# Starting the third stage five ticks earlier beside the second, in a four-stage kernel of graph and expert layers

**Profiler page.** One profiled execution on the slowest core, in us unless ns is written; L12 is line 12 of the kernel. 1 busy time (PEld: TensorE's weight loads), 2 busy tenths in 40 slices (PEclk: granted clock), 3 DMA queues, 4 the chain that ended last, 5 costly groups with the idle time before them and its releaser, 6 DMA issues.

```text
span 766.5 us, 20177 instructions
## 1 busy us (share of the span) xinstructions
PE 667.5 (87%) x4984; PEld 612.1 (80%) x4984; DVE 534.3 (70%) x2681; ACT 526.8 (69%) x1262; POOL 543.6 (71%) x790
## 2 busy tenths in 40 slices
PE   4999997999598897973788599999999999999991
PEld 3888887799466686872466499999999999999991
DVE  4777765177889938998598679855555555677774
ACT  2566676689567788564788467677777777777770
POOL 6999987267689745369666767677777777777761
PEclk9999998899899989886899689999999999999996
DMA  6897640575057625320692123233333222466565
GB/s 183 282 285 214 201 151 29 152 220 161 21 132 181 196 70 151 94 70 18 152 255 81 47 77 81 77 88 86 86 87 85 82 81 76 144 188 202 160 179 159
DMA packets 112653, 101.28 MB, mean 132 GB/s; under 512 B 13566, under 2 KB 95107, under 8 KB 112552
## 3 DMA queue, kind: packets, MB, share of 16 engines
q1 hardware_dynamic: 103016, 82.25, 38.8%
q0 software_dynamic: 8672, 17.08, 6.5%
q10 hardware_dynamic: 864, 0.79, 0.3%
HBM read 62.51 MB, written 38.46 MB: 132 GB/s over the span
## 4 chain that ended last, share of the span: by engine, by line
PE 56%; DVE 15%; POOL 13%; issue 6%; ACT 4%; DMA 3%; SPq 2%; ACTq 0%; POOLq 0%; DVEq 0%
PE PS L1622 23%; PE PS L1605 12%; PE PS L1513 5%; PE PS L1525 4%; POOL q L553 3%; POOL xx L566 3%; PE PS L1583 2%; POOL rstd L571 2%; PE PS L1612 2%; DVE AJ L1234 2%; PE PS L1563 2%; DMA out<-th 1%; POOL slots_dram L606 1%; DVE AJ L1247 1%; PE PS L1571 1%
## 5 line engine op out<-in xcount | busy, mean ns | idle before, releaser
L606 POOL DMA_INDIRECT slots_dram<-rows_sb,slot_i x128 | 126.9, 991 | 38.4 <-issue 34.4
L1348 DVE TENSOR_TENSOR xb<-PS,W2b 128x384 f32<-128x384 f32 x142 | 79.0, 556 | 90.4 <-ACT W2b L840 88.1
L1605 PE MATMUL PS<-w2T,xb 128*128 (+1 forms) x852 | 119.5, 276 | 3.5 <-DVE xb L1348 3.4
L1605 PEld LDWEIGHTS PS<-w2T,xb 128*128 128x128 f32 (+1 forms) x852 | 106.8, 192 | 5.2 <-issue 4.8
L1622 PE MATMUL PS<-W2b,yb 128*128 128x128 f32 x852 | 108.0, 277 | 1.2 <-ACT yb L847 1.2
L1622 PE MATMUL PS<-W2b,xbeta 128*128 128x128 f32 x852 | 107.8, 277 | 0.0
L840 ACT ACTIVATE W2b<-PS 128x384 f32<-128x384 f32 x142 | 69.6, 490 | 55.3 <-PE PS L1622 54.2
L1622 PEld LDWEIGHTS PS<-W2b,yb 128*128 128x128 f32 x852 | 102.1, 194 | 1.4 <-issue 1.4
L1622 PEld LDWEIGHTS PS<-W2b,xbeta 128*128 128x128 f32 x852 | 102.1, 194 | 0.0
L651 POOL DMA_INDIRECT y_dram<-b2b,scatter_i x64 | 63.5, 991 | 21.2 <-issue 9.1
L1525 PEld LDWEIGHTS PS<-W2b,gT 128*128 128x128 f32 x512 | 63.7, 197 | 7.2 <-issue 4.6
(11 more groups left out here) (282 smaller groups left out, 1649.9 us busy)
## 6 DMA issues: line engine op xcount, KB each, us to landing
W2b<-slots_dram SPq DMA_DIRECT2D x142, 66.0 KB
AJ<-in_adj SPq DMA_DIRECT2D x32, 256.0 KB, 3.2
adjT_dram<-AT SPq DMA_DIRECT2D x32, 256.0 KB, 3.2
W1b<-in_L_ffn_W SPq DMA_DIRECT2D x64, 128.0 KB, 2.2
W2b<-in_L_ffn_W SPq DMA_DIRECT2D x64, 128.0 KB, 2.4
AT<-adjT_dram SPq DMA_DIRECT2D x32, 256.0 KB, 3.2
xx<-y_dram SPq DMA_DIRECT2D x52, 128.0 KB
X<-in_x SPq DMA_DIRECT2D x32, 128.0 KB, 3.9
```

The lines of the kernel that those rows point to most:

```text
L606: gp.indirect_dma_start(slots_dram, bass.IndirectOffsetOnAxis(ap=slot_i[:, j, k:k + 1].bitcast(mybir.dt.uint32), axis=0), rows_sb[:, j], N ...
L1348: dve.tensor_tensor(hhT[:, v % 2], ps[3 + v % 2][:, 0:HC * P], sg[:, v % 2], ALU.mult).then_inc(e_hh, 1)
L1605: last = pe.matmul(ps[6 + v % 2][:, 0:D], hhT[0:h, v % 2, c * P:(c + 1) * P], w2T[0:h, bass.ds(e_of, 1), c].rearrange("p o d -> p (o d)"), ...
```

**Timings so far.**

| what | value |
|---|---|
| median of three runs | 765.15 us (764.7 to 770.19) |
| profiled execution: time, span | 768.27 us, 766.5 us |
| PE busy | 667.5 us (87%) |
| DVE busy | 534.3 us (70%) |
| ACT busy | 526.8 us (69%) |
| POOL busy | 543.6 us (71%) |
| chain that ended last, by engine | PE 56%, DVE 15%, POOL 13%, issue 6%, ACT 4%, DMA 3% |
| lines of that chain | L1622 23%, L1605 12% (fourth stage), L1513 5%, L1525 4% (second), L1583 2%, L1563 2% (third) |

**Computes.**

```python
def reference(x, adj, ...):
    x = x + _L0_gnn_ref(_layernorm(x), adj, ...)   # graph convolution: adj @ h, relu
    x = x + _L0_ffn_ref(_layernorm(x), ...)        # 2 of 8 experts for each sample: gelu(x W1 + b1) W2 + b2, then a layer norm
    x = x + _L1_gnn_ref(_layernorm(x), ...)        # gate * (adj @ x theta, degree-normed) + (1 - gate) * x W_h, elu
    x = x + _L1_ffn_ref(_layernorm(x), ...)        # 2 of 8 experts for each token: (silu(x w1) * x w3) w2
    return x
```

**Patch.** The third stage of each half starts five ticks (OVER) sooner, so that its first five ticks lie beside the last five in which the second stage takes new samples; the second half follows, and the number of ticks falls from 82 to 72. For the two ticks (ALONE) in which both stages make products, the second stage's hidden products use banks 2 and 3 alone and the third stage's products banks 4 and 5 alone, each with a buffer depth of one; the first product with the adjacency of each half goes to bank 7. Waits are added for that. The first half's routing is spread over nine ticks, its ranks are taken after that tick's other work on PE, and the tile table is made at the third tick from the end. Dispatches of the first 16 token tiles are spread over 21 ticks in place of 27.

```diff
@@ -341,12 +341,14 @@
 
         M_Z, M_ZT, M_P, M_PR, M_HOM, M_O, M_X3, M_ST3, M_Z3, M_Z3T, M_LG, M_LGC = 1, 2, 3, 4, 5, 6, 7, LAG_ST3, 9, 10, 11, 12
         LAG4 = M_LGC
-        START2 = (0, 2 * HB + M_X3 - 1)
-        START3 = (START2[0] + HB, START2[1] + HB)
+        OVER = 5
+        ALONE = OVER - M_P
+        START2 = (0, 2 * HB - OVER + M_X3 - 1)
+        START3 = (START2[0] + HB - OVER, START2[1] + HB - OVER)
         TICKS = START3[1] + HB + LAG4
         ROUTING = START3[0] + HB + LAG4 - 1
-        ROUTED = ROUTING + 6
-        DISPATCHED = TICKS - 6
+        ROUTED = ROUTING + 9
+        DISPATCHED = TICKS - 4
 
         def within(n, lag, half):
 
@@ -355,6 +357,16 @@
         def nth(n, lag, half):
 
             return half * NQ + n - lag - half * HB
+
+        def h_bank(n, k):
+            return ps[2 + (n % 2 * K if n % HB < HB - ALONE else 0) + k]
+
+        def p_banks(m):
+            first = 4 if m % HB < ALONE else 2 + 2 * (m % 2)
+            return PS[:, first:first + 2]
+
+        def hom_bank(m):
+            return ps[7 if m % HB == 0 else 6]
 
         def over_halves(ffn0, gnn1, t):
             for half in range(BLOCKS):
@@ -766,7 +778,7 @@
                     for k in range(K):
                         act.wait_ge(f_h, n * K + k + 1)
                         for c in range(FC):
-                            act.activation(gT[:, n % 2, k, c], ps[2 + n % 2 * K + k][:, c * S:(c + 1) * S], ACT.Gelu, bias=b1s[:, n, k, c:c + 1]).then_inc(f_g, 1)
+                            act.activation(gT[:, n % 2, k, c], h_bank(n, k)[:, c * S:(c + 1) * S], ACT.Gelu, bias=b1s[:, n, k, c:c + 1]).then_inc(f_g, 1)
 
             def route_exp(b):
                 act.wait_ge(q_sub, b + 1)
@@ -781,7 +793,7 @@
                     act.activation(ee[:, m % 2], mn[:, m % 2], ACT.Exp).then_inc(c_exp, 1)
                 m = n - M_PR
                 if within(n, M_PR, half):
-                    pp = PS[:, 2 + 2 * (m % 2):4 + 2 * (m % 2)]
+                    pp = p_banks(m)
                     act.wait_ge(c_p, m + 1)
                     reused(act, c_hom, m, 2)
                     reused(act, c_o, m, 3, per=3)
@@ -1231,7 +1243,7 @@
                     dve.wait_ge(c_hom, m + 1)
                     dve.wait_ge(c_pr, m + 1)
                     for t in range(T):
-                        last = dve.scalar_tensor_tensor(dd[:, m % 2, t], ps[6][:, t * D:(t + 1) * D], norm[:, m * T + t:m * T + t + 1], het[:, m % 4, t], ALU.mult, ALU.subtract)
+                        last = dve.scalar_tensor_tensor(dd[:, m % 2, t], hom_bank(m)[:, t * D:(t + 1) * D], norm[:, m * T + t:m * T + t + 1], het[:, m % 4, t], ALU.mult, ALU.subtract)
                     last.then_inc(c_o, 1)
                 if new:
                     held(c_st, n * 2 * T + T)
@@ -1275,23 +1287,32 @@
                     route_logits(0)
                 if t == ROUTING + 1:
                     route_probs(0)
-                    of_top(0, 0)
+                    top_mask(0, 0)
                 if t == ROUTING + 2:
-                    of_top(0, 1)
-                    of_chosen(0)
+                    top_first(0, 0)
+                    top_hot(0, 0)
                 if t == ROUTING + 3:
+                    top_mask(0, 1)
+                    top_first(0, 1)
+                    top_hot(0, 1)
+                    route_chosen(0)
+                if t == ROUTING + 4:
+                    route_gates(0)
                     ranks_taken(0)
+                if t == ROUTING + 5:
                     counts_scan(0)
                     counts_tiles(0)
-                if t == ROUTING + 4:
+                if t == ROUTING + 6:
                     counts_full()
                     counts_rest()
-                if t == ROUTING + 5:
+                if t == ROUTING + 7:
                     slots_ranks(0)
                     slots_shift(0)
+                    route_payload(0)
+                if t == ROUTING + 8:
                     slots_of(0, 0)
                     slots_of(0, 1)
-                if t == ROUTING + 6:
+                if t == TICKS - 3:
                     table_split()
                     table_expert(0)
                     table_steps(0)
@@ -1507,10 +1528,10 @@
                     if n == HB:
                         pe.wait_ge(c_pr, HB)
                     pe.wait_ge(w_in[n % 4], n // 4 * 64 + 64)
-                    reused(pe, f_g, n, 2, per=K * FC)
+                    reused(pe, f_g, n, 2 if n % HB < HB - ALONE else 1, per=K * FC)
                     for k in range(K):
                         for c in range(FC):
-                            last = pe.matmul(ps[2 + n % 2 * K + k][:, c * S:(c + 1) * S], W1b[:, n % 4, k, c * P:(c + 1) * P], X0T[:, n * S:(n + 1) * S], start=True, stop=True)
+                            last = pe.matmul(h_bank(n, k)[:, c * S:(c + 1) * S], W1b[:, n % 4, k, c * P:(c + 1) * P], X0T[:, n * S:(n + 1) * S], start=True, stop=True)
                         last.then_inc(f_h, 1)
                 m = n - L_Y
                 if within(n, L_Y, half):
@@ -1558,35 +1579,43 @@
                     pe.wait_ge(c_f1, m + 1)
                     if m > 0:
                         pe.wait_ge(c_o, m * 3 - 2)
+                    if m % HB == 0 and half > 0:
+                        pe.wait_ge(c_lg, m)
+                    if m % HB == 1:
+                        pe.wait_ge(f_sum, (half + 1) * HB * 2)
                     for t in range(T):
                         for j in range(T):
-                            last = pe.matmul(ps[6][:, t * D:(t + 1) * D], AT[:, m % 4, j, t * P:(t + 1) * P], hrel[:, m % 2, j, 0:D], start=(j == 0), stop=(j == T - 1))
+                            last = pe.matmul(hom_bank(m)[:, t * D:(t + 1) * D], AT[:, m % 4, j, t * P:(t + 1) * P], hrel[:, m % 2, j, 0:D], start=(j == 0), stop=(j == T - 1))
                     last.then_inc(c_hom, 1)
                 m = n - M_LG
                 if within(n, M_LG, half):
                     at = nth(n, M_LG, half) + M_Z3T - M_ZT
                     pe.wait_ge(c_xT, at + 1)
                     reused(pe, c_lg, m, 1)
+                    if m % HB == 0:
+                        pe.wait_ge(c_o, m * 3 + 1)
                     for t in range(T):
                         last = pe.matmul(ps[7][:, t * E:(t + 1) * E], turned[:, at % 2, S + t * P:S + (t + 1) * P], cols[:, 2:2 + E], start=True, stop=True)
                     last.then_inc(c_lgp, 1)
                 m = n - M_P
                 if within(n, M_P, half):
                     at = nth(n, M_P, half)
-                    pp = PS[:, 2 + 2 * (m % 2):4 + 2 * (m % 2)]
+                    pp = p_banks(m)
                     if m % HB == 0:
                         pe.wait_ge(c_wc, 1)
-                        pe.wait_ge(f_sum, (m + HB) * 2)
+                        pe.wait_ge(f_g, (m + HB - ALONE) * K * FC)
+                    if m % HB == ALONE:
+                        pe.wait_ge(f_g, (half + 1) * HB * K * FC)
                     pe.wait_ge(c_xT, at + 1)
-                    reused(pe, c_pr, m, 2)
+                    reused(pe, c_pr, m, 1 if m % HB < ALONE else 2)
                     for t in range(T):
                         last = pe.matmul(pp[:, t, 0:3 * D], turned[:, at % 2, t * P:(t + 1) * P], Wc[:].rearrange("p a c -> p (a c)"), start=True, stop=True)
                     last.then_inc(c_p, 1)
 
             for t in range(TICKS):
-                if t == ROUTING + 3:
+                over_halves(ffn0, gnn1, t)
+                if t == ROUTING + 4:
                     ranks(0)
-                over_halves(ffn0, gnn1, t)
 
             pe.wait_ge(q_etab, 1)
             pe.wait_ge(wp_sb, E)
```

**Forecast.** DVE was taken to bound the third stage and, nearly full, the second half's routing; PE filled the second stage alone. 765 - 5 - 10 = 750 us, put at 751.5 for new waits, range 744 to 761.

**Outcome.** The kernel now needs 2.5% less time.

The changed kernel takes 748.97 us (747.68 to 750.14), where the kernel before, timed beside it, takes 767.67 us (764.7 to 773.31): 18.7 us less, ratio 0.9749, 95% interval 0.9706 to 0.9792. The profiled execution has a span of 746.5 us, 20.0 us less than the 766.5 us of before.

A forecast was written before the change was run, and what follows sets the result against it.

The forecast's parts named there:

- no work goes away and only idle time of the bounding engine can be won: Both hand-overs from second to third stage: only idle time of the engine bounding each stretch can be won.
- First half, forecast 5 us: First half's hand-over from second to third stage: the overlap wins 5 us, out of at most 7.5 us.
- a ceiling of 7.5 us: First half: DVE idle time of 4.7 us in five second-stage ticks plus 2.8 us in the hand-over.
- the discount: First half: 5 us taken of 7.5, as POOL, busy 12.92 + 12.29 us, comes close to bounding the overlap.
- Second half, forecast 10 us net: Second half: most of the 20.30 us hand-over falls away, less DVE time beside routing; 10 us net won.
- the six instructions of the tile table: Second half: moving the tile table to the end gives some 2 or 3 us back.
- the third stage's head: Second half: put beside routing that keeps DVE nearly full, it costs about 5 us of DVE time.
- the second half gives more than the first: Both halves' hand-overs: 10 us net won in the second half against 5 us in the first.
- The waits for single-buffered banks: Last two mixed ticks: third stage's second product waits for ScalarE, about 2 us per half, counted within the nets.
- TensorE's holes ahead of the transposes: Hand-overs: PE's idle holes of 7.54 and 5.15 us before the transposes should close.
- the clock not to fall to 0.69 and 0.66 there: Hand-overs: PE's granted clock should no longer fall to 0.69 and 0.66.
- The way to slower: Five mixed ticks: chained bank waits, with dispatches holding POOL, cost 2 us or more a tick: 775 us; slower chance 0.06.

**Why the prediction was right, and where its terms were off.**

The main cause of the 18.7 us is the overlap: with the third stage begun five ticks sooner but the old routing, the kernel took 752.57 us against 768.96 us before, 16.4 us less, while the new routing without the overlap took 763.5 us, 5.5 us less. The overlap fills idle time at the two hand-overs between the second and the third stage. The stretches below are cut at the same matmuls in each trace: the first runs from sample 11 to sample 16 of the second stage and holds the first half's hand-over, the second from sample 16 to sample 22, the third from there to the third stage's sample 20 and holds the second half's.

In the second half the traces point to VectorE's idle time: beside the new routing, its busy time stayed (71.48 and 71.61 us) while the stretch became 8.23 us shorter; 3.4 us of added VectorE work there cost 3.37 us, where 2.90 us of added TensorE work cost 0.25 us. That is one trace each. Over the whole kernel, 6.8 us of VectorE work in both hand-overs cost 5.2 us and 7.2 us of TensorE work cost 6.5 us, of which about 3 us are in no trace, so that a share of TensorE in the second half is not excluded. In the first half the mixed ticks are now full on TensorE and nearly so on VectorE: up to the third stage's first adjacency product PE is busy for 23.05 of 23.13 us and DVE for 20.98, and added work on either cost time (3.61 us for 4.25 of TensorE, 2.50 for 3.4 of VectorE, the latter with TensorE's clock down from 1.00 to 0.94).

- The forecast was 751.5 us, in a range of 744 to 761, and faster. The measured 748.97 us lies 2.5 us under it. The argument that no work goes away and only idle time of the bounding engine can be won held in the main.
- First half, forecast 5 us, under a ceiling of 7.5 us taken from VectorE's idle time. The traced stretch won 7.67 us: DVE's idle time fell by 6.34 us, its busy time by 1.33 us. So the ceiling was about reached, and the two thirds of it that were forecast were too little; the 1.33 us of busy time that fell were not in the forecast, and that the total meets the ceiling so closely is in part luck. The reason given for the discount, that GpSimd comes close to being the bound in the overlap, was wrong in name: TensorE is the full engine in the mixed ticks (23.05 of 23.13 us), GpSimd is busy for 21.07. In the kernel before, the five ticks and the hand-over had as much of the one as of the other (17.54 + 7.66 us of TensorE, 12.92 + 12.29 of GpSimd).
- Second half, forecast 10 us net. The traced stretch won 13.21 us. Two terms made it up. The overlap gave 8.2 us beside the new routing and 9.1 us beside the old (88.59 to 79.50 us). The routing gave 5.0 us without the overlap (88.59 to 83.61) and 4.1 with it; of the 5.0 us, 3.2 are busy time of VectorE that left the stretch, 2.1 us of it the six instructions of the tile table, for which the forecast had 2 to 3 us, and 1.7 us are idle time, which the forecast did not price. The 5 us of VectorE time that the third stage's head was to cost there were not measured by themselves. TensorE's wait for the first half's ranks, 5.50 us before (up to 307.46 us), is 1.52 us after (up to 303.74 us); with the routing put back it is 5.62 us.
- That the second half gives more than the first was forecast for the halves as wholes, and is right only with the routing counted in. Overlap in the first half alone brought the kernel with the new routing from 763.5 to 753.72 us, 9.8 us, overlap in the second alone to 755.59, 7.9 us.
- The waits for single-buffered banks were put at about 2 us in each half. In the second half TensorE's second product of the third stage waits 0.93 us for ScalarE to empty the first, in the first half nothing of 0.2 us or more is waited for. This was over-sized.
- TensorE's holes ahead of the transposes were to close, and the clock not to fall to 0.69 and 0.66 there. In the first half both held (clock 0.69 before, 1.00 after). In the second half the holes before the transposes are gone, but TensorE waits 4.01 and 4.20 us for VectorE. The first of these waits, for VectorE to take the second stage's outputs behind the routing's small steps, was as long in the kernel before (4.25 us); the clock of the 25 us with it (row below) is 0.87. The prediction closed a hole on one engine without asking whether the engine that sets the pace had caught up.

```profile
308.22:333.59 25.37, 19.46 (x106) 16.82 (x105) 23.76 (x113) 13.61 (x36) 11.52 (x21) 0.87 0.21 64
```

- The way to slower, bank waits chained through the mixed ticks with dispatches holding GpSimd, at 2 us or more a tick, did not come about: the wait for a single-buffered bank is the 0.93 us above, and GpSimd's busy time in the third stretch fell from 55.30 to 46.48 us.

The second stretch's 1.34 us go with the clock (0.88 before, 0.93 after, TensorE full in both). It is inferred from that row; nothing was run for it alone. Single runs differ by more: programs that are equal up to sample 11 reached it between 181.95 and 184.19 us. The 2.24 us by which the changed kernel came later there is within that, so one trace of each cannot say whether the change is worth 20 or 22 us; the figure to go by is the 18.7 us of the medians.

**What to carry to other kernels.**

Where one stage drains and the next fills, cut both traces at the same instruction and subtract busy from length for the engine that is full on either side: that idle time is an estimate of what starting the next stage sooner can win, and here most of it was won. Then ask which engine is full in the mixed ticks, because it may be another than the one that bounded the stages alone. And where two changes come together, run each alone: the routing, which looked like housekeeping, was worth 3.6 to 5.5 of the 18.7 us.

**What the runs showed of the hardware that was not expected.**

A full VectorE can be partly a waiting one. The six ticks of the first half from the adjacency product of the fourth sample to that of the tenth hold the same work in the kernel before and in the one with the overlap in the second half alone, up to two records that lie across the cuts. Before, then that kernel, columns as in the stretches above:

```profile
227.58:248.96 21.38, 18.94 (x112) 14.22 (x113) 21.38 (x121) 16.20 (x48) 19.65 (x31) 1.00 0.82 194
```
```profile
227.60:247.69 20.09, 18.89 (x113) 13.64 (x113) 18.49 (x119) 15.90 (x49) 18.99 (x30) 1.00 0.88 213
```

DVE is busy for 21.38 of 21.38 us in the one and 18.49 of 20.09 in the other. One small instruction, done six times, accounts for the difference of 2.89 us: it costs 3.1 us more (busy us, mean ns, from 231 to 252 us; again before, then the other kernel):

```profile
L1263 DVE TENSOR_SCALAR qc<-mvc 128x4 f32<-128x4 f32 x6 | 4.1, 688 | 0.0
```
```profile
L1275 DVE TENSOR_SCALAR qc<-mvc 128x4 f32<-128x4 f32 x6 | 1.0, 164 | 0.0
```

What differs is where it falls against POOL's instructions. The changed kernel's timeline (start us, us, what), where it begins while GpSimd adds two tensors, and the timeline of the kernel with the overlap in the second half alone, where GpSimd makes no addition of that size:

```profile
237.58 0.93 POOL L635 TENSOR_TENSOR X<-X,AJ 128x256 f32<-128x256 f32 x1
237.85 0.69 DVE L1275 TENSOR_SCALAR qc<-mvc 128x4 f32<-128x4 f32 x1
```
```profile
235.30 0.33 POOL L645 TENSOR_TENSOR nbc<-rstd,nmc 128x4 f32<-128x4 f32 x1
235.49 0.16 DVE L1275 TENSOR_SCALAR qc<-mvc 128x4 f32<-128x4 f32 x1
```

The same instruction takes 0.69 us and 0.16 us, and in the first case it ends 0.03 us behind the addition. The GpSimd addition also takes longer there, 0.93 us against 0.73 us in the kernel with the overlap in the second half. The Trainium skill, page "Advanced Engine Details and Errata", section "Mode Summary", says that VectorE's second SBUF port is shared with GpSimd, so that GpSimd's instructions and two-port instructions of VectorE can block each other. The trace agrees with that: 0.69 us beside the addition, 0.16 us without; that the port is the reason was not tested by itself. For the prediction it means that the third stage's ticks of the first half, with DVE busy for 34.50 of 35.70 us, were read too strictly as work. It also fits the two lengths of the first half's stretch without overlap, 85.14 us with the overlap in the second half alone and 88.74 us with the new routing alone, in which DVE was busy for 73.10 and 78.94 us. Against the shorter of them the first half's overlap won 5.1 us in the traces and not 7.7, but the changed kernel's trace has the waiting too, so the longer is the like comparison. Whether such waiting accounts for the spread between whole runs is open.
